# Attention block with mixture of experts: the softmax denominators formed with tokens on partitions

**Profiler page.** One profiled execution on the slowest core, in us unless ns is written; L12 is line 12 of the kernel. 1 busy time (PEld: TensorE's weight loads), 2 busy tenths in 40 slices (PEclk: granted clock), 3 DMA queues, 4 the chain that ended last, 5 costly groups with the idle time before them and its releaser, 6 DMA issues.

```text
span 1489.8 us, 39579 instructions
## 1 busy us (share of the span) xinstructions
PE 1238.2 (83%) x14456; PEld 1130.5 (76%) x14457; DVE 949.7 (64%) x2408; ACT 424.4 (28%) x725; POOL 584.3 (39%) x694
## 2 busy tenths in 40 slices
PE   5988898798789789779979453999999999999930
PEld 4876886687677678668868353999999999999930
DVE  5888889778788698698797744333333333333336
ACT  2443332323323323323423112222222222222200
POOL 3441545444453452543444204013414414415735
PEclk9999998899899989889889766999999999999965
DMA  5210030030120110210200322121221211213328
GB/s 185 91 48 2 2 112 12 2 121 1 52 72 2 62 62 2 80 43 2 80 30 3 106 99 75 36 94 35 100 71 58 100 65 63 98 38 102 117 87 255
DMA packets 70213, 99.23 MB, mean 67 GB/s; under 512 B 6544, under 2 KB 62496, under 8 KB 68816
## 3 DMA queue, kind: packets, MB, share of 16 engines
q1 hardware_dynamic: 51472, 58.25, 12.3%
q0 software_dynamic: 8256, 29.76, 5.9%
q10 hardware_dynamic: 10368, 9.44, 1.8%
HBM read 60.55 MB, written 36.88 MB: 65 GB/s over the span
## 4 chain that ended last, share of the span: by engine, by line
PE 59%; DVE 28%; issue 6%; POOL 4%; ACT 1%; DMA 1%; POOLq 0%; DVEq 0%; ACTq 0%; SPq 0%
PE pM L1109 11%; PE pA L1096 9%; PE pS L1096 9%; PE pY L960 5%; PE pA L876 5%; DVE AT L1229 5%; PE pA L893 4%; PE pM L996 4%; PE pY L1120 3%; DVE AT L1232 2%; DVE big L1256 2%; DVE den L1254 2%; DVE sm L1212 2%; PE pS L898 2%; PE pM L986 2%
## 5 line engine op out<-in xcount | busy, mean ns | idle before, releaser
L876 PE MATMUL pA<-hT_h,big 128*128 128x512 f32 x512 | 177.3, 418 | 20.1 <-issue 16.0
L1564 DVE TENSOR_TENSOR YT<-pS,YT 128x704 f32<-128x704 f32 x72 | 64.2, 892 | 200.6 <-ACT YT L818 200.6
L674 ACT ACTIVATE work<-pA 128x512 f32<-128x512 f32 x224 | 130.1, 592 | 202.0 <-PE pA L876 178.5
L1109 PE MATMUL pM<-big,hT_h 128*128 x864 | 160.4, 286 | 6.1 <-issue 4.1
L1096 PE MATMUL pA<-big,hC_h 128*128 x576 | 147.4, 338 | 1.1 <-DVE hC_l L1551 1.1
L1109 PEld LDWEIGHTS pM<-big,hT_h 128*128 128x128 f32 x864 | 134.9, 189 | 12.2 <-issue 10.1
L1096 PE MATMUL pS<-big,hC_h 128*128 x576 | 139.4, 324 | 0.0
L876 PEld LDWEIGHTS pA<-hT_h,big 128*128 128x128 f32 x512 | 101.1, 198 | 46.8 <-issue 20.0
L1229 DVE STREAM_TRANSPOSE AT<-sm 32x256 f32<-32x256 f32 x256 | 111.2, 434 | 26.5 <-PE pY L960 20.2
L1109 PE MATMUL pM<-big,hT_l 128*128 x432 | 121.4, 281 | 0.0
L694 ACT ACTIVATE sm<-sm 128x128 f32<-128x128 f32 (+1 forms) x128 | 45.4, 362 | 259.8 <-DVE sm L1212 259.6
(11 more groups left out here) (213 smaller groups left out, 3010.1 us busy)
## 6 DMA issues: line engine op xcount, KB each, us to landing
expert_rows<-zrow SPq DMA_DIRECT2D x8, 1152.0 KB
YT<-dispatched_rows SPq DMA_DIRECT2D x72, 128.0 KB, 2.1
expert_rows<-YT ACTq DMA_DIRECT2D x72, 128.0 KB, 1.7
work<-w POOLq DMA_DIRECT2D x6, 1408.0 KB, 7.2
x_sb<-x SPq DMA_DIRECT2D x8, 512.0 KB, 6.9
xr<-x SPq DMA_DIRECT2D x8, 512.0 KB, 4.6
rows<-mod_rows SPq DMA_DIRECT2D x8, 512.0 KB, 5.3
x_after_attention<-x SPq DMA_DIRECT2D x8, 512.0 KB, 3.3
```

The costliest lines, as they stand in the source:

```text
L674: nc.scalar.activation(dst, src, ACT.Copy).then_inc(s_pe, 1)
L876: last = mm(pA[:, (KD + 7 * g + i) % 2, :], still, moving, start=(k == 0 and m == 0), stop=(k == KD - 1 and m == 2))
L1109: last = mm(pXY[:, 1, 0:D], still, moving, start=(c == 0 and m == 0), stop=(c == FC - 1 and m == 2))
L1564: v.tensor_tensor(hh[:, :, :], p13[1][:, :, 0:FF // 2], gg[:, :, :], ALU.mult).then_inc(s_mu, 1)
```

**Timings so far.**

- time, median of 3 runs: 1487.15 us (1486.45 to 1491.12)
- span of the profiled execution: 1489.8 us
- TensorE (PE) busy: 1238.2 us, 83%
- VectorE (DVE) busy: 949.7 us, 64%
- GpSimd (POOL) busy: 584.3 us, 39%
- ScalarE (ACT) busy: 424.4 us, 28%

**Reference program.**

```python
HEADS, DIM_HEAD, BLOCK, EPS = (16, 64, 16, 1e-08)      # x: 8 x 512 x 256, 4 pooled levels
for lvl, (ql, kl, vl) in enumerate(qkvs):
    ...                                                # S: scores in blocks of 16
    A = jnp.exp(S - S.max(-1, keepdims=True))
    y = jnp.einsum('bnij,bnjd->bnid', A, v1b)
    Av = A.sum(-1)
    ...
    y = jnp.repeat(y, 2 ** lvl, axis=1)
    Av = jnp.repeat(Av, 2 ** lvl, axis=1)
    seq_key = (idx >> lvl << lvl) + (2 ** lvl - 1)
    keep = seq_key <= idx
    Ysum = Ysum + jnp.where(keep[None, :, None], y, 0.0)
    Asum = Asum + jnp.where(keep[None, :], Av, 0.0)
out = Ysum / (Asum + EPS)[..., None]
out = out @ w_out.T + b_out
```

**Change tried.** The denominators are formed with tokens on partitions, as 128 x 4 x 16. Two matmuls with 0/1 matrices bring the pooled sums to the partitions of their tokens (`pooled_sums`, after the query and key projections of group 0), VectorE adds them and takes the reciprocal (`add_sums`), and writes the result twice, as columns 0 to 15 and 32 to 47 of a 128-column tile. In group 1 four transposes bring it to 48 partitions; VectorE takes the high part of all of them and puts the low part in place of the second copy. So one selector matmul for each of 8 chunks covers both parts, where there were two. The broadcasts are issued in three pieces (chunks 0 and 1, 2 and 3, 4 to 7) with V projections and products between them, and the divisions in two. Several small buffers move into space of others.

```diff
@@ -129,8 +131,12 @@
                   for i in range(2))
         wout_sb = sb("wout_sb", [P, 8, D])
         bias_row = wout_sb[:, 0:1, :]
-
-        den_h, den_l = (big[:, 2 * WQ + i * SEQ:2 * WQ + (i + 1) * SEQ] for i in range(2))
+        ones = wout_sb[:, 6, 0:P]
+        dtok = wout_sb[:, 4:6, :].rearrange("p a n -> p (a n)").rearrange("p (t h) -> p t h", t=TT)
+        rs_done = wout_sb[:, 7, 0:TT * HEADS].rearrange("p (t h) -> p t h", t=TT)
+        rsm = wout_sb[:, 6, P:2 * P].rearrange("p (u t h) -> p u t h", u=2, t=TT)
+
+        den_hl = big[:, 2 * WQ:2 * WQ + SEQ]
         wout_h, wout_l = (big[:, 2 * WQ + 2 * SEQ + i * 8 * D:2 * WQ + 2 * SEQ + (i + 1) * 8 * D]
                           .rearrange("p (c n) -> p c n", c=8) for i in range(2))
         rout_sb = sb("rout_sb", [P, KD, EXPERTS])
...
@@ -961,30 +964,37 @@
                                       skip_group_check=True)
                     last.then_inc(s_y, 1)
 
+            def pooled_sums(b):
+
+                pe.wait_ge(s_rsd, b + 1)
+                if some(KD * b):
+                    pe.wait_ge(s_t2e, KD * b)
+                to = pM[:, 1, 0:TT * HEADS]
+                mm(to, cst[:, C_S4:C_S4 + P], rsm[:, 0, :, :].rearrange("p t h -> p (t h)"), start=True, stop=False)
+                mm(to, cst[:, C_S5:C_S5 + P], rsm[:, 1, :, :].rearrange("p t h -> p (t h)"),
+                   start=False, stop=True).then_inc(s_dg, 1)
+
             def sums_transposed(b):
 
-                pe.wait_ge(s_rsd, b + 1)
+                pe.wait_ge(s_dt, b + 1)
                 if some(b):
                     pe.wait_ge(s_lg, b)
                 if some(b):
                     pe.wait_ge(s_pb, b)
                 pe.wait_ge(s_ba, 5 * b + 1)
-                for u in range(UNITS):
-                    last = nc.tensor.transpose(pM[0:HEADS, u // 4, (u % 4) * P:(u % 4 + 1) * P],
-                                               rs_done[:, u, :], ident)
+                for t in range(TT):
+                    last = nc.tensor.transpose(pM[:, 0, t * P:(t + 1) * P], dtok[:, t, :], ident)
                 last.then_inc(s_rt, 1)
 
-            def broadcast_sums(b):
-                pe.wait_ge(s_rd, b + 1)
+            def broadcast_sums(b, chunks):
                 pe.wait_ge(s_dl, b + 1)
                 if isinstance(b, int) and b == 0:
                     pe.wait_ge(s_late, 48)
                     pe.wait_ge(s_woh, 2)
-                    pe.wait_ge(s_wol, 3)
-                for c in range(8):
+                    pe.wait_ge(s_wol, 2)
+                for c in chunks:
                     pe.wait_ge(s_yn, 8 * b + c + 7)
-                    mm(pM[:, c % 2, :], sel_p[:, c, :], den_h, start=True, stop=False)
-                    mm(pM[:, c % 2, :], sel_p[:, c, :], den_l, start=False, stop=True).then_inc(s_bc, 1)
+                    mm(pM[:, c % 2, :], sel_p[:, c, :], den_hl, start=True, stop=True).then_inc(s_bc, 1)
 
             def projection(b, half):
...
@@ -1019,7 +1029,7 @@
                 pe.wait_ge(s_ohs, b + 1)
                 flat = ohs[:, :, :].rearrange("p t e -> p (t e)")
                 mm(pM[:, 1, 0:TT * EXPERTS], cst[:, C_TRI:C_TRI + P], flat, start=True, stop=True)
-                mm(pM[:, 1, TT * EXPERTS:2 * TT * EXPERTS], ones[:, :], flat,
+                mm(pM[:, 1, TT * EXPERTS:2 * TT * EXPERTS], ones, flat,
                    start=True, stop=True).then_inc(s_px, 1)
 
             transposed_x(0)
...
@@ -1034,6 +1044,8 @@
                 for g in range(GROUPS):
                     if head(b):
                         heads_qk(b, g)
+                    if g == 0 and tail(b):
+                        pooled_sums(b - 1)
                     if g == 0 and late(b):
                         route(b - 2)
                     if g == 1 and tail(b):
...
@@ -1043,7 +1055,14 @@
                     if head(b):
                         heads_v(b, g, (0,))
                         scores(b, g)
-                        heads_v(b, g, (1, 2))
+                    if g == 1 and tail(b):
+                        broadcast_sums(b - 1, (0, 1))
+                    if head(b):
+                        heads_v(b, g, (1,))
+                    if g == 1 and tail(b):
+                        broadcast_sums(b - 1, (2, 3))
+                    if head(b):
+                        heads_v(b, g, (2,))
                     if g == GROUPS - 1 and following(b):
                         transposed_x(b + 1)
                     if g == 0:
...
@@ -1055,7 +1074,7 @@
                         products(b, g - 1)
                     if tail(b):
                         if g == 1:
-                            broadcast_sums(b - 1)
+                            broadcast_sums(b - 1, (4, 5, 6, 7))
                         if g == 2:
                             projection(b - 1, 1)
                         if g == 3:
...
@@ -1239,29 +1258,41 @@
                             dst = MG[q, e, :, 64:64 + P].rearrange("p c (n r s) -> p c n r s", r=16, s=4)[:, :, :, :, 3]
                         v.transpose(dst, flat[:, 2 * TT + 2:, :]).then_inc(s_at, 1)
 
+            def keep_sums(b):
+
+                dve.wait_ge(s_rs, 16 * b + 16)
+                v.tensor_copy(rs_done[:, :, :], rs[:, 0:TT, :]).then_inc(s_da, 1)
+                unit_of = cst[:, C_UNIT:C_END].rearrange("p (u t) -> p u t", u=2)
+                for u in range(2):
+                    last = v.tensor_tensor(rsm[:, u, :, :], rs[:, TT + u:TT + u + 1, :].broadcast_to([P, TT, HEADS]),
+                                           unit_of[:, u, :].unsqueeze(2).broadcast_to([P, TT, HEADS]), ALU.mult)
+                last.then_inc(s_rsd, 1)
+
+            def add_sums(b):
+
+                dve.wait_ge(s_dg, b + 1)
+                dve.wait_ge(s_da, 2 * b + 1)
+                v.scalar_tensor_tensor(rs_done[:, :, :], pM[:, 1, 0:TT * HEADS].rearrange("p (t h) -> p t h", t=TT),
+                                       SUM_EPS, rs_done[:, :, :], ALU.add, ALU.add).then_inc(s_da, 1)
+                dve.wait_ge(s_da, 2 * b + 2)
+                v.reciprocal(dtok[:, :, 0:HEADS], rs_done[:, :, :]).then_inc(s_dr, 1)
+                dve.wait_ge(s_dr, b + 1)
+                v.tensor_copy(dtok[:, :, 32:32 + HEADS], dtok[:, :, 0:HEADS]).then_inc(s_dt, 1)
+
             def sums(b):
 
                 dve.wait_ge(s_rt, b + 1)
-                v.tensor_scalar(den[:, :], pM[0:HEADS, 0, :], SUM_EPS, None, ALU.add).then_inc(s_dn, 1)
-                n = 5 * b + 1
-                for s, lo, cnt in ((2, 0, 8), (4, P, 4), (8, P + 64, 2), (16, P + 96, 1)):
-                    dve.wait_ge(s_dn, n)
-                    to = den[:, :].rearrange("p (n r s) -> p n r s", r=32, s=s)[:, :, 16:32, s - 1]
-                    v.tensor_tensor(to, to, pM[0:HEADS, 1, lo:lo + 16 * cnt].rearrange("p (n r) -> p n r", r=16),
-                                    ALU.add).then_inc(s_dn, 1)
-                    n += 1
-                dve.wait_ge(s_dn, n)
-                v.reciprocal(den[:, :], den[:, :]).then_inc(s_rd, 1)
-                dve.wait_ge(s_rd, b + 1)
-                v.tensor_copy(den_h[0:HEADS, :], den[:, :]).then_inc(s_dh, 1)
+                v.tensor_copy(den_hl[0:32 + HEADS, :], pM[0:32 + HEADS, 0, :]).then_inc(s_dh, 1)
                 dve.wait_ge(s_dh, b + 1)
-                v.tensor_tensor(den_l[0:HEADS, :], den[:, :], f32(den_h)[0:HEADS, :], ALU.subtract).then_inc(s_dl, 1)
-
-            def divide(b):
-                dve.wait_ge(s_ye, 8 * b + 8)
-                if some(2 * b):
-                    dve.wait_ge(s_op, 2 * b)
-                for c in range(8):
+                v.tensor_tensor(den_hl[32:32 + HEADS, :], pM[32:32 + HEADS, 0, :], f32(den_hl)[32:32 + HEADS, :],
+                                ALU.subtract).then_inc(s_dl, 1)
+
+            def divide(b, chunks):
+                if chunks[0] == 0:
+                    dve.wait_ge(s_ye, 8 * b + 8)
+                    if some(2 * b):
+                        dve.wait_ge(s_op, 2 * b)
+                for c in chunks:
                     dve.wait_ge(s_bc, 8 * b + c + 1)
                     v.tensor_tensor(YT[:, c, :], pM[:, c % 2, :], YT[:, c, :], ALU.mult).then_inc(s_yn, 1)
...
@@ -1416,18 +1447,15 @@
             v.tensor_copy(mrow[3], pS[0:BATCH, 0, D:2 * D]).then_inc(s_mod, 1)
             v.tensor_scalar(mrow[2], pS[0:BATCH, 1, 0:D], 1.0, None, ALU.add).then_inc(s_mod, 1)
             low_wqkv(1)
-            dve.wait_ge(s_b0, 6)
-
-            def keep_sums(b):
-
-                dve.wait_ge(s_rs, 16 * b + 16)
-                v.tensor_copy(rs_done[:, :, :], rs[:, :, :]).then_inc(s_rsd, 1)
+            dve.wait_ge(s_b0, 5)
 
             def body(b):
                 if tail(b):
                     keep_sums(b - 1)
                 if head(b):
                     split_pooled(b)
+                if tail(b):
+                    add_sums(b - 1)
                 if late(b):
                     choose(b - 2)
                 for g in range(GROUPS):
...
```

(43 more changed lines are left out.)

**After the run.** Run time went up by 3.2%.

| | before | after |
|---|---|---|
| time, median | 1488.71 us (4 runs beside it) | 1536.39 us (1532.56 to 1538.32, 4 runs) |
| ratio, 95% interval | | 1.0315 (1.0287 to 1.0342) |
| span of the profiled execution | 1489.8 us | 1533.3 us |
| VectorE busy | 949.7 us | 894.7 us |
| TensorE busy | 1238.2 us | 1248.1 us |

A forecast was written before the change was run, and what follows sets the result against it. Attention was taken as a chain alternating between TensorE and VectorE, so a stall on either counts. Six steady iterations lose 14 us, the first 3, the drain gains 8: +9 us, 1496 us, range 1476 to 1509.

The forecast's parts named there:

- That TensorE would stand still in group 0: Group 0: selector matmuls, ahead of routing, V projections and scores, wait for the row sum copy; TensorE stands still about 5.4 us.
- What this delays: Group 0: products that release the transposes slip by as much as the 5.4 us wait, plus 1 us for slower matmuls.
- the term for the clock: Group 0, behind the wait: 1 us added for slower matmuls, after a granted clock of 0.59 over 9.5 us elsewhere.
- The gain in group 1: Group 1: shorter denominator work on VectorE; of 9 us removed, the output projection starts about 4.1 us earlier.
- The first iteration: First steady iteration, where the old cast was not held up: loses about 3 us.
- The last full iteration: Counted among the six steady iterations, each losing net about 2.3 us.
- The drain: Part behind the last iteration with heads: no projections to delay, so it gains about 8 us.
- strongest way to the other side: Delayed work meets slack; group 1 gives 7 us back against 5.4, with the drain about 1468 us; faster 0.20.

**Why the forecast had the direction and not the size.**

The measured outcome, 47.7 us slower (ratio 1.0315, interval 1.0287 to 1.0342), has one main cause: the two small matmuls with 0/1 matrices that bring the pooled row sums to their tokens (the selector matmuls) stand in TensorE's list ahead of routing, V projections and scores of group 0. The row sums come later than TensorE gets there, so TensorE stands still for 5.7 to 5.8 us in each of seven iterations, all its later work waits with it, and behind the wait that work runs at a lower clock. With only these two matmuls (and VectorE's use of them) moved behind the V projections the changed kernel took 1480.44 us, 56 us less, and was 0.8% faster than the kernel before. With only a wait of this kind put into the kernel before, it took 1551.19 us, 61 us more. A second, smaller cost is the new order of broadcasts and divides, 23 us; against both stands a gain of 36 us from the new way to form the denominators.

The forecast was 1496 us, 9 us slower, range 1476 to 1509. Point by point:

- **That TensorE would stand still in group 0** was right. Forecast 5.4 us, measured 5.83 us in the iteration looked at. The row sum copy started 4.50 us behind the end of TensorE's projections, as in the kernel before; copy and two masking passes over the row sums (0.82 us of them), which the selector matmuls also wait for, held TensorE for the other 1.33 us.
- **What this delays** was right in kind and too small. Forecast: 5.4 us of delay and 1 us for slower matmuls, 6.4 per iteration. Measured: from the row sum copy to VectorE's first pass over the transposed sums in group 1 it took 27.8 to 28.2 us in the five iterations of the loop, where it had taken 18.4 to 19.7; in the mean of seven iterations the loss is 9.1 us (63.7 us in all). This is the step that failed: the term for the clock was put at 1 us and measured about 3, and the time of the selector matmuls themselves (0.91 us) was left out. The granted clock was 1.00 over routing, V projections and scores before (7.65 us) and 0.70 after (10.52 us), 2.9 us more for the same work. With the wait filled by 46 matmuls whose result isn't read, TensorE still could not start the useful work earlier, but the clock was 1.00, the same work took 7.63 us and the kernel 1514.09 us, 22 us less: about 3 us an iteration. The forecast had a row from which to size this: a clock of 0.59 over 9.5 us behind a wait of 5.04 us. For a stretch in which TensorE is busy throughout, that is 9.5 times 0.41, an estimate of up to 3.9 us. The Trainium skill, "TensorE: Matmul & The Clock Gate", section "What's actually happening", says that "the default state is throttled, and activity releases the throttle"; the traces agree, as matmuls without any use kept the clock at 1.00 through and behind the wait, where standing still left 0.70 behind it.
- **The gain in group 1**, forecast as 4.1 us, was 4.25 us in the mean of the five iterations of the loop (from the first pass over the transposed sums to the next row sum copy 88.31 us before, 84.06 after). The forecast gave reasons why most of the removed work would not arrive, and two of them are in the trace: late products (VectorE waits 3.04 us for them) and ScalarE's copy of the results, no longer hidden (1.97 us). It did not name the longest wait, that of TensorE for a divide that stands behind the transposes (4.19 us), and it took these costs as belonging to the change. They belong to its order: with broadcasts and divides together again behind the products, and nothing else changed, the kernel took 1513.03 us, 23 us less, and the same stretch took 81.0 us, a gain of 7.3 us an iteration out of the 9.2 us that VectorE was to be rid of there. (With that edit the group 0 stretch was 1.0 us longer than in the changed kernel.) VectorE is busy for 13.0 us between the first pass and the low parts of the results in either order, and that stretch lasts 14.73 or 18.91 us. So the 4.1 came out right with part of its reasons.
- **The first iteration**, forecast to lose 3 us, lost 11.2. Group 0 lost 6.6, and the stretch behind the first pass got 4.6 us longer, where it got shorter in all others. The forecast had allowed for its fast cast (0.41 us, not 4.6), but not for the order: there VectorE waited 6.3 us for products and 5.3 us for ScalarE's copy, and with broadcasts and divides together again these were 1.4 and 0.3 us and the stretch took 71.7 us, not 81.7 (77.1 in the kernel before). **The last full iteration**, counted as a steady one at 2.3 us, lost 9.7: 11.7 in group 0, of which 2.0 came back.
- **The drain**, forecast to gain 8 us, gained 3.1 behind the last row sum copy. From the first pass over the transposed sums on it was 6.9 us shorter. Ahead of that pass it was 3.7 us longer: TensorE now has the selector matmuls and the routing to do between the wait and the products (877.36 to 881.72 us, 4.4 us), where the routing had been done before the copy.
- The sum: the five iterations of the loop and the last full one lost 34 us, not 14 (20 more), the first one 11.2, not 3 (8 more), the drain gained 5 less, and the start of the kernel took 1.6 us more. That is 35 of the 39 us between forecast and result, and why the start got longer is not known; the rest is the difference between medians and profiled executions (47.7 and 43.5 us).

The forecast's strongest way to the other side, that the delay would meet slack, did not come about. What would have made the kernel faster was another thing: with both orders put right, selector matmuls behind the V projections and broadcasts together behind the products, it took 1453.07 us (ratio 0.9751, interval 0.9724 to 0.9778). The two costs add up within a few us: moving the selector matmuls gives 56 us alone and 60 behind the other edit.

What stays open: how the 61 us of the wait in the kernel before split between delay and clock was not tried. Its trace allows an estimate: TensorE stands still for about 5.1 us, and the stretch from the row sum copy to the first pass over the transposed sums is 8.1 us longer in the mean of seven iterations (26.4 and 18.4 us), which leaves about 3 us for the clock, as in the changed kernel. Which of the two new orders, that of broadcasts or that of divides, costs more of the 23 us was not taken apart.

**What to carry to other kernels.**

A small instruction with a late operand costs what stands behind it in its engine's list, not its own time: before it is put in, compare when the engine gets there with when the operand is ready, and put it behind work that is ready. For TensorE, add what the clock takes behind the wait, read from the same work at both clocks. When a change shortens a chain between two engines and also reorders their lists, time the reordering as a change of its own: here the split of broadcasts and divides cost 23 to 27 us that the shorter chain did not need.

**What the runs showed of the hardware.**

**A cast in SBUF and GpSimd.** The cast of 16x512 elements took 0.41 us in the first and last iteration of the kernel before and 4.6 to 5.0 us in the six between. The timeline of a slow one with GpSimd beside it, and then of the last one:

```profile
547.65 2.37 POOL L549 TENSOR_TENSOR xr<-xr,rows 128x1024 f32<-128x1024 f32 x1
...
547.70 4.59 DVE L1256 CAST big<-den 16x512 fp32r<-16x512 f32 x1
...
549.97 1.05 POOL L498 TENSOR_TENSOR qP<-work 128x512 f32<-128x512 f32 x1
```

```profile
843.78 0.41 DVE L1256 CAST big<-den 16x512 fp32r<-16x512 f32 x1
```

During the slow ones GpSimd runs its tensor operations back to back; beside the last one it only issues indirect transfers, and beside the first it has no operation at all. The cast that took its place reads PSUM (48x512 elements) and took 0.68 us in all eight iterations; GpSimd's tensor operations ran beside it only in the first. The Trainium skill, "VectorE: DVE Perf Modes", section "Mode 2×_2P — use both read ports for one tensor", says that copies within SBUF can use both read ports and that PSUM has only one; and "GPSIMD Engine Reference", section "Specifications", says that GpSimd shares these interfaces with VectorE and contends with such instructions. The times fit both, 0.41 us without GpSimd's tensor operations and 4.6 to 5.0 us with them; that the ports are the cause is argued, not shown.
